# Feed-forward quantised once per tile of 704 columns, with 16-bit magnitudes and scale parts on GpSimd

**Profiler page.** The page is one execution under the profiler, slowest core; times in us unless marked ns, Lnnn a source line. Parts: engine busy times, 40 slices in busy tenths (PEclk is TensorE's granted clock), DMA queues, the critical chain, the costliest instruction groups (busy, mean ns, idle before and its releaser), DMA issues.

```text
span 4658.7 us, 57579 instructions
## 1 busy us (share of the span) xinstructions
PE 3565.0 (77%) x20618; PEld 1884.0 (40%) x20618; DVE 2906.1 (62%) x7506; ACT 1547.8 (33%) x3130; POOL 1382.0 (30%) x1580
## 2 busy tenths in 40 slices
PE   3668877788777887788776887778877788778876
PEld 2333434344434444344343443434444344434323
DVE  5635584865838566585656757486583865749437
ACT  1213333333323333233332333333333333323341
POOL 1321132332414223241323413233141422324214
PEclk8779988899888998899988998889998899989887
DMA  1012101121020210202102111112101121020200
GB/s 57 1 34 74 29 19 35 32 62 34 3 58 10 62 35 3 67 1 62 35 3 67 40 31 28 35 32 62 35 3 35 32 62 34 3 66 1 71 19 10
DMA packets 96911, 160.62 MB, mean 34 GB/s; under 512 B 13905, under 2 KB 33233, under 8 KB 95569
## 3 DMA queue, kind: packets, MB, share of 16 engines
q1 hardware_dynamic: 96592, 156.60, 13.0%
HBM read 81.05 MB, written 58.72 MB: 30 GB/s over the span
## 4 chain that ended last, share of the span: by engine, by line
PE 33%; DVE 27%; issue 17%; POOL 12%; ACT 5%; DMA 4%; SPq 1%; POOLq 0%; DVEq 0%; another core or an unknown queue 0%; ACTq 0%
DVE NM L1327 5%; POOL HQ L683 5%; PE PS L1032 5%; POOL SC L678 3%; PE PS L926 3%; DMA BIG<-content_parts_d 3%; PE PS L807 2%; PE PS L741 2%; PE PS L776 2%; DVE SC L1273 2%; DVE ST L1239 2%; PE PS L777 2%; PE PS L1037 2%; PE PS L759 2%; PE PS L1011 2%
## 5 line engine op out<-in xcount | busy, mean ns | idle before, releaser
L1086 ACT ACTIVATE BIG<-PS 128x512 f32<-128x512 f32 (+3 forms) x1536 | 701.2, 489 | 928.2 <-PE PS L777 925.3
L1327 DVE TENSOR_REDUCE NM<-PS 128x1 f32<-128x512 f32 (+3 forms) x1536 | 803.8, 549 | 126.1 <-PE PS L762 108.0
L759 PE MATMUL PS<-BIG 128*128 128x512 f16 (+3 forms) x1536 | 498.0, 355 | 302.9 <-DVE NM L1327 210.9
L776 PE MATMUL PS<-BIG 128*128 128x512 f16 (+3 forms) x1536 | 514.7, 342 | 132.0 <-ACT BIG L1086 50.3
L926 PE MATMUL PS<-WGU_hi,SC 128*128 128x352 f16 x2048 | 500.2, 339 | 79.8 <-DVE SC L1447 67.4
L678 POOL TENSOR_TENSOR SC<-SC 128x352 f16<-128x352 f32 x256 | 238.9, 933 | 926.2 <-DVE SC L1282 926.2
L777 PE MATMUL PS<-QX,KX 128*128 128x512 f16 (+3 forms) x1536 | 508.6, 338 | 0.0
L630 POOL TENSOR_SCALAR_AFFINE_SELECT BIG<-BIG 128x512 f32<-128x512 f32 x256 | 165.0, 645 | 894.0 <-ACT BIG L1086 892.9
L654 POOL TENSOR_TENSOR SC<-SC 128x512 f32<-128x512 f32 x128 | 162.1, 1266 | 815.1 <-DVE SC L1485 815.1
L683 POOL TENSOR_TENSOR HQ<-SC,BMH 128x352 f16<-128x352 f16 x512 | 391.4, 786 | 20.1
L759 PEld LDWEIGHTS PS<-BIG 128*128 128x128 f16 x1536 | 152.7, 101 | 583.7 <-DVE NM L1327 411.0
(11 more groups left out here) (188 smaller groups left out, 6214.6 us busy)
## 6 DMA issues: line engine op xcount, KB each, us to landing
BIG<-rope_parts_d SPq DMA_DIRECT2D x192, 256.0 KB, 3.8
rope_parts_d<-SC SPq DMA_DIRECT2D x128, 256.0 KB, 2.4
BIG<-content_parts_d SPq DMA_DIRECT2D x128, 128.0 KB, 5.4
XU<-n_L_attn_a_hidden_states SPq DMA_DIRECT2D x8, 1024.0 KB, 5.6
content_parts_d<-SC SPq DMA_DIRECT2D x64, 128.0 KB, 2.5
XV<-XU SPq DMA_DIRECT2D x8, 1024.0 KB, 4.8
out_y<-XV SPq DMA_DIRECT2D x8, 1024.0 KB, 4.5
content_parts_d<-CLQ SPq DMA_DIRECT2D x32, 128.0 KB, 2.6
```

The costliest lines, as they stand in the source:

```text
L759: last = mm(o[:, 0:w], q[:, s, qt * P:(qt + 1) * P], kk[:, s, k0:k1], start=True, stop=not diagonal)
L776: mm(o[:, 0:q1 - q0], kk[:, s, kt * P:(kt + 1) * P], q[:, s, q0:q1], start=True, stop=False)
L1086: ac.activation(PT[:, n % 2, s, 0:q1 - q0], ring(u, kind)[:, 0:q1 - q0], ACT.Exp, scale=SCALE_B).then_inc(e_done, 1)
L1327: ve.tensor_reduce(out, o[:, 0:k1 - k0], AX.X, ALU.max, negate=True).then_inc(m_done, 1)
```

**Old kernel.**

| what | value |
|---|---|
| median of 3 runs | 4657.64 us (4655.62 to 4665.99) |
| span of the profiled execution | 4658.7 us |
| TensorE busy | 3565.0 us (77%) |
| VectorE busy | 2906.1 us (62%) |
| ScalarE busy | 1547.8 us (33%) |
| GpSimd busy | 1382.0 us (30%) |
| chain that ended last, by engine | TensorE 33%, VectorE 27%, issue 17%, GpSimd 12%, ScalarE 5%, DMA 4% |

**Reference program.**

```python
def fp4_quant_dequant(x):
    xb = x.reshape(shape[:-1] + (shape[-1] // BLOCK, BLOCK))     # BLOCK = 16
    scale = jnp.max(jnp.abs(xb), axis=-1, keepdims=True) / 6.0
    scale = jnp.maximum(scale, jnp.float32(1e-12))
    xn = xb / scale
    idx = jnp.searchsorted(_MID, jnp.abs(xn))    # 0.25 0.75 1.25 1.75 2.5 3.5 5.0
    q = _GRID[idx] * jnp.sign(xn) * scale        # 0 0.5 1 1.5 2 3 4 6
    return q.reshape(shape)

def fp4_linear(x, w):
    return jnp.einsum('bsk,nk->bsn', fp4_quant_dequant(x), fp4_quant_dequant(w))

gate = fp4_linear(x, w_gate)                     # 256 -> 704
y = fp4_linear(x, w_up)
h = jax.nn.silu(gate) * y
return fp4_linear(h, w_down)                     # 704 -> 256
```

**Change tried.** Hidden values are quantised once per tile of 704 columns, not per half of 352. The addend that rounds a value to the grid came from masking the exponent bits; it now comes from the magnitude, which ScalarE writes as bf16, and one VectorE operation with a maximum and a product on 16-bit values. The scale and its two parts (a bf16 top and the rest) are made on GpSimd; VectorE makes only the reciprocal that it multiplies by. VectorE's feed-forward becomes five programs merged by their model times, where it was two. The transposes take one part of the 704 columns at a time, and the weights of the down product are laid in six chunks of 128 columns (the last 64).

```diff
-            def quantise(src, t1, t2, bm, nb, up, done, t0, dt):
-                go, wait = chain[0].go, chain[0].wait
-                yield t0
-                go(ve.tensor_reduce(bm[:, 0, :], blocks(src), AX.X, ALU.max, apply_absolute_value=True))
...
-                go(ve.tensor_scalar(bm[:, 1, :], bm[:, 0, :], up / 6.0, up * 1e-12, ALU.mult, ALU.max))
...
-                go(ve.reciprocal(bm[:, 2, :], bm[:, 1, :]))
-                go(ve.tensor_scalar(bm[:, 3, :].bitcast(I32), bm[:, 1, :].bitcast(I32), TOP_BITS, None,
-                                    ALU.bitwise_and))
...
-                go(ve.tensor_scalar(bm[:, 2, :], bm[:, 2, :], up * (1.0 - 2.0 ** -23), None, ALU.mult))
-                go(ve.tensor_tensor(bm[:, 4, :], bm[:, 1, :], bm[:, 3, :], ALU.subtract))
...
-                go(ve.tensor_tensor(blocks(t1), blocks(src), spread(bm[:, 2, :], nb), ALU.mult))
...
-                go(ve.tensor_scalar(t2.bitcast(I32), t1.bitcast(I32), EXPONENT, None, ALU.bitwise_and))
...
-                go(ve.tensor_scalar(t2, t2, 1.0, MAGIC, ALU.max, ALU.mult))
...
-                ve.tensor_tensor(t1, t1, t2, ALU.add).then_inc(done, 1)
+            def scaled(x, bm, nb, max_ready, number, done, t0, dt):
+                go, wait = chain[0].go, chain[0].wait
+                yield t0
+                ve.tensor_reduce(bm[:, 0, :], blocks(x), AX.X, ALU.max,
+                                 apply_absolute_value=True).then_inc(max_ready, 1)
+                yield t0 + 0.3 * dt
+                dve.wait_ge(max_ready, number)
+                n = go(ve.tensor_scalar(bm[:, 2, :], bm[:, 0, :], SIXTH_DOWN, 1e-12, ALU.mult, ALU.max))
+                yield t0 + 0.4 * dt
+                wait(n)
+                n = go(ve.reciprocal(bm[:, 2, :], bm[:, 2, :]))
+                yield t0 + 0.6 * dt
+                wait(n)
+                ve.tensor_tensor(blocks(x), blocks(x), spread(bm[:, 2, :], nb), ALU.mult).then_inc(done, 1)
+
+            def rounded(x, magnitude, abs_ready, number, done, t0, dt):
+                yield t0
+                dve.wait_ge(abs_ready, number)
+                n = chain[0].go(ve.tensor_scalar(magnitude, magnitude, HALF_STEPS_TO, GRID_STEP, ALU.max, ALU.mult))
+                yield t0 + 0.4 * dt
+                chain[0].wait(n)
+                ve.tensor_tensor(x, x, magnitude, ALU.add).then_inc(done, 1)
...
+            def scales(bm, top, done, before_it):
+                po.tensor_scalar(bm[:, 1, :], bm[:, 0, :], X_UP / 6.0, X_UP * 1e-12, ALU.mult, ALU.max)\
+                  .then_inc(done, 1)
+                po.tensor_scalar(top, bm[:, 0, :], X_UP / 6.0, X_UP * 1e-12, ALU.mult, ALU.max).then_inc(done, 1)
+                pool.wait_ge(done, before_it + 2)
+                po.tensor_tensor(bm[:, 3, :], bm[:, 1, :], top, ALU.subtract).then_inc(done, 1)
...
+                        act.wait_ge(hscaled, i + 1)
+                        if i >= 1:
+                            act.wait_ge(h_rounded, i)
+                        ac.activation(HM, HB[:, i % 2, :], ACT.Abs).then_inc(habs_ready, 1)
...
-GU_AT, TANH_AT, HT_AT, HTC_AT, DOWN_AT, ADD_AT = -0.55, -0.24, 1.7, 1.8, 1.05, 1.6
+GU_AT, TANH_AT = -0.55, -0.24
+QA_AT, QB_AT, ABS_AT, Q_POOL_AT, H_POOL_AT = 0.3, 1.3, 0.9, 0.45, 1.6
+HT_AT, DOWN_AT, ADD_AT = (2.0, 2.35), 2.65, 3.1
...
-                       (at[k] + HT_AT, "ht", k), (at[k] + HTC_AT, "htcopy", k)]
+                       (at[k] + H_POOL_AT, "hpool", i), (at[k] + DOWN_AT, "down", i), (at[k] + ADD_AT, "add", i)]
...
             def ff(*args):
-                return side_by_side(ff_chains(*args), ff_adds(*args))
+                return side_by_side(ff_inputs(*args), ff_hidden(*args), ff_scaled(*args),
+                                    ff_rounded(*args), ff_adds(*args))
```

More of the change, by code:

```diff
@@ L24 @@
 BLK = 16
-HCH = ((0, 128), (128, 128), (256, 96))
+HCH = [(128 * j, min(128, HID - 128 * j)) for j in range(6)]
 STACK_DMAS = 10
@@ L30 @@
 MASKED = -1e30
-MAGIC = 1.5 * 2 ** 22
-EXPONENT = 0x7F800000
-TOP_BITS = -32768
+GRID_STEP = 2.0 ** 22
+HALF_STEPS_TO = 1.5
+NO_SIGN = 0x7FFFFFFF
+SIXTH_DOWN = float(np.float32(1 / 6)) * (1.0 + 2.0 ** -22)
 RSQRT_SEED = float(0x5F3759DF)
@@ L64, in go, with wait @@
         ins.then_inc(self.sem, 1)
-    def wait(self):
-        self.eng.wait_ge(self.sem, self.n)
+        return self.n
+    def wait(self, n=None):
+        self.eng.wait_ge(self.sem, n or self.n)
     def step(self, ins):
@@ L150, in ff_times @@
         for p in range(4):
-            ev += [(pair[p], "pair", p), (pair[p] + 0.9, "pairpool", p), (pair[p] + 1.4, "xt", p),
-                   (pair[p] + 1.5, "xtcopy", p)]
+            ev += [(pair[p], "pair", p), (pair[p] + 0.3, "pairscale", p), (pair[p] + 0.55, "pairabs", p),
+                   (pair[p] + 0.9, "pairpool", p),
+                   (pair[p] + 1.4, "xt", p), (pair[p] + 1.5, "xtcopy", p)]
     for k in range(n):
-        ev += [(at[k] + GU_AT, "gu", k), (at[k] + TANH_AT, "tanh", k), (at[k], "h", k), (at[k] + 0.85, "hpool", k),
-               (at[k] + HT_AT, "ht", k), (at[k] + HTC_AT, "htcopy", k)]
+        ev += [(at[k] + GU_AT, "gu", k), (at[k] + TANH_AT, "tanh", k), (at[k], "h", k)]
         if k % 2:
-            ev += [(at[k] + DOWN_AT + 1.0, "down", k // 2), (at[k] + ADD_AT + 1.0, "add", k // 2)]
-    return sorted(ev), t + 1.7
+            i = k // 2
+            ev += [(at[k] + QA_AT, "scaled", i), (at[k] + Q_POOL_AT, "hscale", i), (at[k] + QB_AT, "rounded", i),
+                   (at[k] + ABS_AT, "habs", i),
+                   (at[k] + H_POOL_AT, "hpool", i), (at[k] + DOWN_AT, "down", i), (at[k] + ADD_AT, "add", i)]
+            for part in range(2):
+                ev += [(at[k] + HT_AT[part], "ht", 2 * i + part), (at[k] + HT_AT[part] + 0.1, "htcopy", 2 * i + part)]
+    return sorted(ev), t + 2.2
 def build(nc, x, wsh, bsh, wv, bv, wo, bo, wkv, gkv, wkd, wvd, wq, wqd, wkr, wqr, wob, wg, wu, wd,
@@ L214, in build @@
         VB = sb("VB", [P, 2, NT, G, 32])
-        HQ = sb("HQ", [P, 2, 2, 384], F16)
+        HQ = sb("HQ", [P, 2, 768], F16)
         ST6 = sb("ST6", [P, NT, 6])
@@ L223, in build @@
         RDA = sb("RDA", [P, NT])
-        BMX = sb("BMX", [P, 2, 5, 32])
-        BMH = sb("BMH", [P, 2, 5, HH // BLK])
+        BMX = sb("BMX", [P, 2, 4, 32])
+        BMXT = sb("BMXT", [P, 2, 32], BF16)
+        BMH = sb("BMH", [P, 2, 4, HID // BLK])
+        BMHT = sb("BMHT", [P, 2, HID // BLK], BF16)
         YTS = XT2[:, 0, :].rearrange("p (b n) -> p b n", b=2)
@@ L255, in pa @@
             return PA1[:, at:at + w] if kt < 2 else PA2[:, at - 1920:at - 1920 + w]
[L258 to L268, removed]
+        QM = SC[:, 0:512].bitcast(BF16).rearrange("p (b n) -> p b n", b=2)
+        XQ = SC[:, 512:768].bitcast(F16)
+        XQP = SC[:, 1024:3072].bitcast(F16).rearrange("p (h n) -> p h n", h=2)
+        TH = SC[:, 3072:3072 + HH]
+        HM = SC[:, 3424:3424 + HH].bitcast(BF16)
+        HV = SC[:, 3776:3776 + HH].bitcast(F16)
+        HB = SC[:, 4128:4128 + 2 * HID].rearrange("p (b n) -> p b n", b=2)
+        HQT = SC[:, 5536:6304].bitcast(F16).rearrange("p (h n) -> p h n", h=2)
         SQ = SC[:, 0:512]
@@ L333, in build @@
         o_added = psem("o_added")
+        xmax_ready = psem("xmax_ready")
+        xscale_ready = psem("xscale_ready")
+        xscaled = psem("xscaled")
+        xabs_ready = psem("xabs_ready")
         xq_ready = psem("xq_ready")
@@ L340, in build @@
         h_ready = psem("h_ready")
+        hmax_ready = psem("hmax_ready")
+        hscale_ready = psem("hscale_ready")
+        hscaled = psem("hscaled")
+        habs_ready = psem("habs_ready")
         hq_ready = psem("hq_ready")
@@ L397, in weight_tiles @@
                 return WGU[0][:, :, cols], WGU[1][:, :, cols], src.rearrange("p (k n) -> p k n", k=KC)
-            m = HCH[(n - 11) % 3][1]
+            m = HCH[n - 11][1]
             return WD[0][0:m, n - 11, :], WD[1][0:m, n - 11, :], src[0:m, :]
@@ L606, in prologue @@
                           VB[:, :, :, :, :].rearrange("p a t s d -> p (a t s d)"), KX[:, :, :], QX[:, :],
-                          WD[0][:, :, :], WD[1][:, :, :], HQ[:, :, :, :]):
+                          WD[0][:, :, :], WD[1][:, :, :], HQ[:, :, :]):
                     ch.go(po.memset(m, 0.0))
@@ L661, in ff @@
             def ff(xb, tiles, first, t0, k, before):
                 for t, kind, i in ff_times(tiles, first)[0]:
-                    if kind == "pairpool":
+                    if kind == "pairscale":
+                        yield t0 + k * t
+                        pool.wait_ge(xmax_ready, i + 1)
+                        if i >= 2:
+                            pool.wait_ge(xq_parts, 2 * i - 2)
+                        scales(BMX[:, i % 2, :, :], BMXT[:, i % 2, :], xscale_ready, 3 * i)
+                    elif kind == "pairpool":
@@ L665, in ff @@
                         yield t0 + k * t
                         pool.wait_ge(xq_ready, i + 1)
+                        if i >= 1:
```

(127 more changed lines are left out.)

14 lines of the change are left out of this document (removed).

**After the run.** The edit cost 6.3% of the run time.

The changed kernel takes 4955.88 us (median of 4 runs, 4953.86 to 4956.77) where the kernel before takes 4659.95 us beside it: ratio 1.063, 95% interval 1.0615 to 1.0645, about 296 us slower. The span of the profiled execution is 4954.2 us. VectorE did lose work, 2906.1 to 2510.7 us, and the kernel still became longer.

What follows compares the result with a forecast made beforehand. The prediction took VectorE to set the pace in the feed-forward stretches. A gain of 42 us per batch, 30 net of latency, gave 240 us over eight batches, less some 20 for queueing: 4,440 us, range 4,300 to 4,590.

Steps and rivals of the forecast that it cites:

- VectorE set the pace before, and the change takes work off it: In the feed-forward stretches VectorE was busiest; the change would remove 3 us per tile, 1.5 per pair, 480 us in all.
- The full passes: VectorE's quantising per tile: six passes of 352 columns become three of 704, at an estimated 0.96 us, saving some 0.3 us.
- The half beside the maxima of attention: Half a feed-forward tile in the stretch with attention's maxima: about 6.6 us before, expected to fall to about 5 us.
- The step that failed: Feed-forward: the single-buffered loop of products, tanh and two gelu passes, about 3.9 us per half, allows halves of 5 and 4.3 us.
- Some 20 us is lost to engines queueing behind attention work: Deduction from the 240 us gain of eight batches, for engines held behind attention work in their fixed order.
- The way named for a slower outcome: The longer VectorE, ScalarE, GpSimd chain queues behind attention, adding 1 us per tile: about 4,790 us; slower had chance 0.08.
- Some 4 us of added latency at each start and end of the pipeline: Cost of whole 704-column tiles at three pipeline starts and ends, leaving 30 us net of the 42 us gain per batch.

**Why the prediction was wrong.**

I predicted 4,440 us (4,300 to 4,590); 4955.88 us was measured.

The main cause of the measured outcome: where the new table of model times places the operations in the engines' fixed orders. The longer quantising chain now stands in series with the gate and up products. TensorE takes the transposes ahead of products that are ready, and waits there for GpSimd's parts (229.7 us in place of 42.9 over the run, and 159.6 in place of 62.1 for the inputs, counting products and not weight loads); VectorE takes the residual add, which waits for the down product, between the two passes of a gelu (231.5 us in place of 82.4). With three positions in the table moved and every operation of the change kept, the kernel took 4688.83 us: the ratio to before fell from 1.063 to 1.0036. Alone, the residual add behind the gelu gave 4855.69 us, the rounding ahead of the next tile's gelu 4838.17 us, and the inputs' transposes 0.2 of a unit later 4871.76 us. The Trainium skill, "PSUM — Partial Sum Buffer", section "Engine vs sequencer instructions", says that the queues of ScalarE, VectorE and GpSimd are strictly first in, first out and that matmuls start in program order; the trace agrees, with products held for 3 us behind transposes although their bank was free.

Point by point:

- VectorE set the pace before, and the change takes work off it. Right, and oversized: 395 us went (2906.1 to 2510.7), not 480. The quantising of the hidden values fell by 2.8 us per tile (852 to 491 us of VectorE's time, against 3 forecast), that of the inputs by only 0.8 us per pair (295 to 242 us, against 1.5). The full passes came out as estimated (0.92 us against 0.96), but the rounding add of an input pair took 1.23 us, where it had taken 0.74 before, and the small scaling operation of a tile 0.38 us. The half beside the maxima of attention, which the gain was counted from, took 6.4 us before by the starts of its gelu, not 6.6.
- The step that failed: that with VectorE relieved only the loop of products, tanh and two gelu passes would be left, 3.9 us per half, so that halves would take 4.3 to 5 us. A tile that runs alone took 13.6 us, 6.8 us per half. The loop itself was sized well: 3.6 us for the half whose products ran at the full clock. The sum counted that loop with its own members and did not look at what the new table puts between them: the transposes with their wait for GpSimd (3 us), and the add with its wait for the down product (1.3 us, and 0.4 us for the add). The rest is the clock: TensorE stood idle for 2.2 and 1.0 us ahead of the two groups of transposes, the granted clock of the stretch was 0.75, and the gate and up products behind them took 3.7 us where those of the other half took 2.0. Over the whole run TensorE was busy 3695.5 us in place of 3565.0 with as many products, at a granted clock of 0.859 in place of 0.894.
- "Some 20 us is lost to engines queueing behind attention work": mis-sized by more than ten times and put down to the wrong work. The queueing is behind the feed-forward's own operations, and it is there with no attention beside: the last four tiles of the program, which run alone, were 13.6 us apart at first, where they had been 10.2 us apart.
- The way named for a slower outcome, a chain that queues at each hop and lengthens each tile by 1 us, was the right kind, though it too put the queueing behind attention work. The loss was 2.3 us per tile as a mean (296 us by 128 tiles), and the forecast gave this outcome 8%. It was not even: three tiles in the middle of the first phase of a batch lost 0.7 us together, and most lay where the transposes of the input pairs stand (12 us per batch in the first phase) and at the phases' ends (20 us per batch), of 37 to 38 us per batch in all.
- Some 4 us of added latency at each start and end of the pipeline: too small for the ends of the changed kernel. From the end of the last gate and up product to the end of the last residual add it took 7.4, 6.1 and 6.2 us longer than before in the three phases with a feed-forward; with the three positions moved, 1.7, 3.7 and 1.7 us longer.

Why it is not faster even with the three positions moved is only partly known. In a stretch of three tiles beside attention, VectorE was busy 36.57 of 37.80 us before, and 30.56 of 36.10 us with the moves: 6 us of VectorE's work went and 1.7 us came back. Alone, two tiles gained 1.8 us (20.1 to 18.3). Against this the three phase ends together stay 7.1 us per batch longer than before, an estimated 57 us over eight batches. Whether that is the longer chain's length or still its positions was not tried, nor what sets the pace beside attention once VectorE has room.

**What to carry to other kernels.**

Work taken off the busiest engine comes back only as far as the next wait in the fixed orders allows: before counting the gain, write down each engine's new order around the critical loop and look for an operation that waits on a slower chain and stands ahead of one that is ready. A change that makes a chain longer or coarser needs its positions set anew, and which way is found by runs: making the rounding earlier gained 118 us and putting the inputs' transposes later 84 us, but with the transposes of the hidden values put later, in one row with their copies and the down product, the kernel took 5328.77 us, 373 us more. Where all engines are half idle and the granted clock falls, look for a loop of waits, and add up its members between two starts of the same operation.

**What the runs showed of the hardware.**

Some VectorE operations are held while some of GpSimd's run. In the changed kernel the rounding add of an input pair took 681 to 1909 ns for the same shape (minimum, median, maximum):

```profile
L1322 DVE TENSOR_TENSOR XN<-XN,SC x64: 681/1075/1909, 142.9 to 4864.2; 128x512 f32<-128x512 f32 x64
```

The 32 that began with GpSimd idle took 690 ns on average; the 32 that began during one of GpSimd's subtractions or products of 128x704 values took 1457 to 1909 ns and ended some 0.55 us after that operation had ended. Likewise the scaling of 44 values at 4901.99 took 0.94 us beside GpSimd's product (4901.51, 1.38 us) and ended 0.04 us behind it; the 50 of these that began with GpSimd idle took 183 ns on average. The Trainium skill, "SBUF — State Buffer", section "SBUF: two separate sides", states that VectorE (in a two-port mode, or with two SBUF inputs against a GpSimd operation that reads SBUF) and GpSimd share a pair of ports as an exclusive lock for a whole instruction; these durations agree. Beside GpSimd's short operations no such hold shows: in the kernel with the three positions moved, 41 of the same adds began during a scaling of 128x32 values (0.32 us) and took 689 ns on average. No run here shows what this costs in the kernel's time.
